# A sandwich layer on eight cores: load order, a norm split over two engines, gate tiles moved to another buffer, and output DMAs moved from SyncE's to ScalarE's queue

**Profile.** How to read it: one execution, slowest core, us unless ns; L and a number is a source line. 1 busy time by engine, 2 the same in 40 slices (tenths; PEclk the granted TensorE clock), 3 DMA queues, 4 the chain that set the end, 5 groups by cost and what they waited for, 6 DMA issues and landing times.

```text
span 3337.4 us, 56955 instructions; the slowest of 8 cores (3322.4 to 3337.4 us)
## 1 busy us (share of the span) xinstructions
PE 3244.2 (97%) x19984; PEld 1702.0 (51%) x19984; DVE 1539.3 (46%) x4293; ACT 974.4 (29%) x1754; POOL 82.5 (2%) x161
## 2 busy tenths in 40 slices
PE   4899999999999999999999999999999999999998
PEld 3765555555555555544444444444644445544443
DVE  5856666666666666631101135301264412324345
ACT  2546666666665666620001010101200001100002
POOL 1000000000000000000000000000000000000000
PEclk8999999999999999999999999999999999999999
DMA  9928556556555655674232575732456423138996
GB/s 162 158 33 112 99 91 114 91 91 103 91 91 96 107 99 99 138 237 137 89 101 89 135 234 152 190 104 85 165 150 177 142 90 115 55 127 275 312 305 232
DMA packets 132036, 456.68 MB, mean 137 GB/s; under 512 B 15152, under 2 KB 58800, under 8 KB 113328
## 3 DMA queue, kind: packets, MB, share of 16 engines
q1 hardware_dynamic: 115296, 307.59, 28.4%
q0 software_dynamic: 16464, 145.44, 28.2%
HBM read 506.14 MB, written 159.38 MB: 199 GB/s over the span
## 4 chain that ended last, share of the span: by engine, by line
PE 91%; DMA 3%; DVE 3%; DVEq 1%; issue 1%; another core or an unknown queue 0%; SPq 0%; ACT 0%; POOL 0%; ACTq 0%; POOLq 0%
PE pb L607 26%; PE pb L551 26%; PE pb L746 24%; PE pb L658 5%; PE pb L642 3%; DVE stx L946 2%; DMA BIG<-xin 1%; PE pb L668 1%; PE pb L636 1%; PE pb L638 1%; PE pb L728 1%; PE pb L755 1%; DMA XREG<-s_y 1%; PE pb L684 1%; PE pb L591 1%
## 5 line engine op out<-in xcount | busy, mean ns | idle before, releaser
L551 PE MATMUL pb<-BIG,WREG 128*128 128x512 bf16 x4096 | 1049.6, 379 | 5.0 <-DMA WREG<-wq 5.0
L746 PE MATMUL pb<-WREG,BIG 128*128 128x512 bf16 x4096 | 908.1, 380 | 3.5 <-DMA WREG<-s_w 3.5
L607 PE MATMUL pb<-WREG,BIG 128*128 128x512 bf16 x4096 | 885.3, 379 | 0.0
L746 PEld LDWEIGHTS pb<-WREG,BIG 128*128 128x128 bf16 x4096 | 401.1, 98 | 487.1 <-issue 7.5
L607 PEld LDWEIGHTS pb<-WREG,BIG 128*128 128x128 bf16 x4096 | 400.4, 98 | 481.5
L551 PEld LDWEIGHTS pb<-BIG,WREG 128*128 128x128 bf16 x4096 | 379.8, 97 | 320.5 <-issue 7.4
L850 ACT ACTIVATE WREG<-pb 128x512 bf16<-128x512 f32 x704 | 415.7, 599 | 281.5 <-PE pb L642 229.2
L1117 DVE BATCH_NORM_STATS2 XREG<-XREG 128x6 f32<-128x512 bf16 x128 | 88.5, 694 | 694.7 <-ACT XREG L885 694.4
L860 ACT COPY XREG<-pb 128x387 f32<-128x387 f32 x512 | 246.6, 482 | 141.7 <-PE pb L658 140.2
L885 ACT CAST XREG<-pb 128x512 bf16<-128x512 f32 x128 | 75.0, 586 | 719.1 <-PE pb L607 718.3
L658 PEld LDWEIGHTS pb<-XREG,WREG 128*128 128x128 bf16 x3072 | 219.1, 98 | 113.8 <-issue 4.3
(11 more groups left out here) (107 smaller groups left out, 1993.0 us busy)
## 6 DMA issues: line engine op xcount, KB each, us to landing
WREG<-s_w SPq DMA_DIRECT2D x296, 512.0 KB, 4.4
WREG<-wq POOLq DMA_DIRECT2D x32, 1024.0 KB, 12.5
s_w<-wo POOLq DMA_DIRECT2D x32, 1024.0 KB, 22.6
s_w<-wb POOLq DMA_DIRECT2D x32, 1024.0 KB, 22.3
y<-XREG SPq DMA_DIRECT2D x64, 512.0 KB, 6.9
BIG<-xin POOLq DMA_DIRECT2D x20, 1024.0 KB, 67.0
s_at<-WREG SPq DMA_DIRECT2D x128, 128.0 KB, 5.6
BIG<-s_at SPq DMA_DIRECT2D x16, 1024.0 KB, 16.1
```

Source lines behind the costliest of these rows:

```text
L551: mm = pe.matmul(bank[:], lhs[:, kt * 128:kt * 128 + 128], BT[:, x0:x0 + 4, kt * 128:kt * 128 + 128], start=(kt == 0), stop=(kt == KT - 1))
L607: mm = pe.matmul(pb[tt][:], RR[:, g, 4 * pc + k, 128 * tt:128 * tt + 128], WP[pc][:, 512 * k:512 * k + 512], start=(pc == 0 and k == 0), s ...
L746: mm = pe.matmul(pb[bank][:], RR[:, 1, 4 * pc + k, 128 * tt:128 * tt + 128], WP[pc][:, 512 * k:512 * k + 512], start=(pc == 0 and k == 0), ...
```

**Old kernel.**

| what | value |
|---|---|
| measured times of three runs, us | 3929.88, 3781.97, 3332.9 |
| time of the profiled execution | 3339.2 us |
| its span on the slowest core (core 7) | 3337.4 us |
| spans of the eight cores | 3322.4 to 3337.4 us |
| TensorE busy | 3244.2 us, 97% of the span |
| VectorE busy | 1539.3 us, 46% |
| ScalarE busy | 974.4 us, 29% |
| GpSimd busy | 82.5 us, 2% |
| TensorE's share of the chain that ended last | 91% |
| last x_norm of the ramp starts | 207.1 us |
| last matmuls with Wk of the ramp start | 220.8 us |

**Task.**

```python
x = x + _layernorm(_L0_attn_ref(_layernorm(x), Wq, Wk, Wv, Wo))     # attention layer
x = x + _layernorm(_L0_ffn_ref(_layernorm(x), W_base, b_base, W_gate, W_thr, b_thr, A_w, B_w))

# _L0_attn_ref: 32 query heads of 128, one K and V head, rope, window 512 in steps of 256
Q = (x @ Wq.T).reshape(B, S, H, DH).transpose(0, 2, 1, 3); K = x @ Wk.T; V = x @ Wv.T
scores = einsum("bhqd,bkd->bhqk", Qw, Kw) * scale
attn = sigmoid(scores); attn = attn / sum(attn)          # windows are blended linearly
return out @ Wo.T

# _L0_ffn_ref: base matrix plus 8 gated rank-16 adapters
base = einsum("bsd,od->bso", x, W_base) + b_base
adapted = softmax(xf @ W_gate.T) - sigmoid(xf @ W_thr + b_thr[0]) * 0.125
w = adapted * (adapted >= 0); w = w / wsum
return base + einsum("ner,ne,eor->no", einsum("nd,erd->ner", xf, A_w), w, B_w) * 2.0
```

**Change tried.** Five things are changed together.

- GpSimd's load order in the ramp: token tile 1 now comes ahead of Wk and Wv, the first head's query weights one tile earlier; SyncE's rope tables wait for tile 6 instead of tile 4.
- The ramp's normalisation is split: VectorE scales columns 0 to 3071, ScalarE columns 3072 to 4095 (`x_scale`), and TensorE waits for ScalarE before the fourth group. From tile 4 on, ScalarE's square root for the next tile comes after the first group's copy, not the second.
- The order of query parts: while tiles 16 to 19 come in, 8 parts run instead of 16; the last stretch has 24 parts, (head, chunk) = (0, 3), (1, 2), (1, 3), instead of 16.
- The gate tiles (`HA` and others) lie in the slot of token tile 0 instead of over the staging buffers, ScalarE's wait for the staging stores is gone, and the reload of tile 0 comes in the middle of pass 0.
- Loads and stores that finish the first half's outputs (`fin_load`, `out_stores`, `tail_load` and the reload into `BT`) are issued by ScalarE's queue instead of SyncE's, without being tied to passes, except the last four tiles' stores. VectorE finishes tiles 0 to 7 in passes 8 to 12 (two, two, two, one, one) instead of passes 9 to 14 (two, two, one, one, one, one).

```diff
--- before.py
+++ after.py
@@ -38,32 +38,30 @@
     return t if t < 16 else t - 4
 
 
+RAMP_PLAN = [(4, 8, [(0, 0)]), (8, 12, [(1, 0)]), (12, 16, [(0, 1), (1, 1)]), (16, 20, [(0, 2)])]
+RAMP_REST = [(0, 3), (1, 2), (1, 3)]
+
+
 def ramp_stream():
     out = []
-    todo = []
-
-    def queries(left):
-        for _ in range(-(-len(todo) // left)):
-            out.append(todo.pop(0))
-
     for r in range(NX):
-        ch = r // 4
+        todo = []
+        for lo, hi, heads in RAMP_PLAN:
+            if lo <= r < hi:
+                parts = [("q", n, i, p) for n, i in heads for p in range(8)]
+                each = len(parts) // (hi - lo)
+                todo = parts[each * (r - lo):each * (r - lo + 1)]
         for k in range(4):
             out.append(("t", r, k))
             if k == 0 and r > 0:
                 out.append(("f", r - 1, 3))
                 if r % 4 == 0:
-                    out.append(("k", ch - 1))
-                    if ch - 1 in QUERY_OF:
-                        todo += [("q", n, QUERY_OF[ch - 1], p) for n in range(RAMPH) for p in range(8)]
+                    out.append(("k", r // 4 - 1))
             elif k > 0:
                 out.append(("f", r, k - 1))
-            span = 8 if ch in (1, 2) else 4
-            pos = (r - 4) % 8 if ch in (1, 2) else r % 4
-            if todo:
-                queries(4 * (span - pos) - k)
+            out += todo[len(todo) * k // 4:len(todo) * (k + 1) // 4]
     out += [("f", NX - 1, 3), ("k", 4)]
-    return out + [("q", n, 3, p) for n in range(RAMPH) for p in range(8)]
+    return out + [("q", n, i, p) for n, i in RAMP_REST for p in range(8)]
 
 
 PIECES = [(n, i) for n in range(H - 2) for i in range(4)]
...
@@ -309,13 +309,13 @@
         B2 = [XREG[:, 20768 + 512 * i:21280 + 512 * i] for i in range(2)]
         HWT = XREG[:, 21792:22816]
         ST8 = XREG[:, 22816:23584].bitcast(F32).rearrange("p (t s) -> p t s", t=8)
-        HA = XREG[:, 0:2192].bitcast(F32).rearrange("p (t s) -> p t s", t=8)
-        HWB = XREG[:, 2192:3216]
-        GZ = XREG[:, 3216:3344].bitcast(F32).rearrange("p (t e) -> p t e", t=8)
-        GM = XREG[:, 3344:3360].bitcast(F32)
-        GT = XREG[:, 3360:3376].bitcast(F32)
-        GS = XREG[:, 3376:3392].bitcast(F32)
-        GI = XREG[:, 3392:3408].bitcast(F32)
+        HA = BIG[:, 0:2192].bitcast(F32).rearrange("p (t s) -> p t s", t=8)
+        HWB = BIG[:, 2192:3216]
+        GZ = BIG[:, 3216:3344].bitcast(F32).rearrange("p (t e) -> p t e", t=8)
+        GM = BIG[:, 3344:3360].bitcast(F32)
+        GT = BIG[:, 3360:3376].bitcast(F32)
+        GS = BIG[:, 3376:3392].bitcast(F32)
+        GI = BIG[:, 3392:3408].bitcast(F32)
         OS = ([XREG[:, 16384 + 2048 * i:18432 + 2048 * i].bitcast(F32) for i in range(2)]
               + [XREG[:, 2048 * i:2048 * i + 2048].bitcast(F32) for i in range(2)])
 
@@ -328,7 +328,7 @@
             sp.dma_start(out=ident[:], in_=ident_in.ap()).then_inc(s_id, 16)
             for dst, src in ((mask_sb, mask_in), (al_sb, al_in), (bthr_sb, bthr)):
                 sp.dma_start(out=dst[:], in_=src.ap()).then_inc(s_const, 16)
-            sp.wait_ge(x_ld[4], 16)
+            sp.wait_ge(x_ld[6], 16)
             sp.dma_start(out=COS, in_=cos_in.ap()).then_inc(s_tab, 16)
             sp.dma_start(out=SS, in_=ss_in.ap()).then_inc(s_tab, 16)
 
@@ -417,38 +417,18 @@
             for g in range(2):
                 if g == 0:
                     sp.wait_ge(t2_pe, 32)
-                    for tt in range(8):
+                    for tt in range(1, 8):
                         a_load(1, tt)
                 for p, (pg, c, tiles, banks) in enumerate(F_PASS):
                     if pg != g:
                         continue
-                    if p == 8:
-                        for b in range(2):
-                            sp.wait_ge(y_st[b], 16 * 8)
-                        sp.wait_ge(yn_dv, 16)
-                        fin_load(sp, 0)
                     for pc in range(8):
+                        if p == 0 and pc == 4:
+                            sp.wait_ge(t3_pe, 1)
+                            a_load(1, 0)
                         if pc == 4 and g == 0 and 1 <= c <= 4:
                             y_store(8 + 2 * c - 2)
                             y_store(8 + 2 * c - 1)
-                        if p in (10, 11) and pc in (1, 5):
-                            k = 2 * (p - 10) + pc // 5
-                            out_stores(sp, k)
-                            fin_load(sp, k + 1)
-                        if 12 <= p <= 15 and pc == 2:
-                            out_stores(sp, p - 8)
-                            if p < 15:
-                                fin_load(sp, p - 7)
-                            else:
-                                tail_load(sp, 0)
-                                tail_load(sp, 1)
-                        if F_SETB <= p < F_SETB + 4 and pc == 2:
-                            tt = p - F_SETB
-                            out_stores(sp, 8 + tt)
-                            sp.wait_ge(fin_dv, 8 + tt + 1)
-                            if tt < 2:
-                                tail_load(sp, tt + 2)
-                            sp.dma_start(out=BT[:, tt, :], in_=s_y.ap()[12 + tt]).then_inc(yb_ld[tt], 16)
                         if p < F_LAST:
                             w_load(128 + 8 * p + pc + 8)
                     if g == 0:
@@ -493,13 +473,14 @@
                              in_=src.ap()[2 * (u % 32):2 * (u % 32) + 2]).then_inc(pc_ld, 16)
 
             x_load(0)
+            x_load(1)
             gp.dma_start(out=wk_sb, in_=wk.ap()).then_inc(kv_ld, 16)
             gp.dma_start(out=wv_sb, in_=wv.ap()).then_inc(kv_ld, 16)
-            for r in (1, 2, 3, 4):
+            for r in (2, 3):
                 x_load(r)
             wq_load(0)
-            x_load(5)
-            x_load(6)
+            for r in (4, 5, 6):
+                x_load(r)
             wq_load(1)
             for r in range(7, 16):
                 x_load(r)
@@ -567,6 +548,8 @@
                     sl = slot_of(TILE_ORDER[r])
                     if grp == 0:
                         pe.wait_ge(xn_dv, r + 1)
+                    if grp == 3:
+                        pe.wait_ge(xn_ac, r + 1)
                     if x >= 2:
                         pe.wait_ge(tx_ac, x - 1)
                     for k in range(8):
@@ -806,7 +789,14 @@
                     ac.wait_ge(r_dv, ri - 1)
                 ac.copy(QB[ri % 2], pb[ROPE_BANK[key]][:]).then_inc(r_ac, 1)
 
+            def x_scale(r):
+                t = BT[:, slot_of(TILE_ORDER[r]), 3072:4096]
+                ac.wait_ge(rn_dv, r + 1)
+                ac.activation(t, t, AF.Identity, scale=rnx[r % 2][:, 0:1],
+                              bias=rnx[r % 2][:, 1:2]).then_inc(xn_ac, 1)
+
             x_sqrt(0)
+            x_scale(0)
             for ev in RAMP:
                 if ev[0] == "t":
                     r, grp = ev[1], ev[2]
@@ -814,8 +804,11 @@
                     sl = slot_of(TILE_ORDER[r])
                     ac.wait_ge(tx_pe, x + 1)
                     ac.copy(BT[:, sl, 1024 * grp:1024 * grp + 1024], pbt[2 + x % 2]).then_inc(tx_ac, 1)
-                    if grp == 1 and r + 1 < NX:
-                        x_sqrt(r + 1)
+                    if r + 1 < NX:
+                        if grp == (1 if r < 3 else 0):
+                            x_sqrt(r + 1)
+                        if grp == 3:
+                            x_scale(r + 1)
                 elif ev[0] == "k":
                     ch = ev[1]
                     r_copy(("k", ch))
@@ -911,10 +904,6 @@
                         for grp in range(4):
                             if TURN_COPY[g, tt + 1, grp] == "ac":
                                 turn_copy(g, tt + 1, grp)
-                    if tt == 0:
-                        for st in range(8):
-                            ac.wait_ge(a_st[st], 16 * 8 * (2 + g))
-                        ac.wait_ge(bs_dv, 64 * (2 + g))
                     gate_copy(g, tt)
                     if tt == 4:
                         gate_exp(g, 0)
@@ -924,9 +913,23 @@
                     for c in range(4):
                         y_sqrt(8 + 2 * c)
                         y_sqrt(8 + 2 * c + 1)
+            for b in range(2):
+                ac.wait_ge(y_st[b], 16 * 8)
+            ac.wait_ge(yn_dv, 16)
+            for k in range(8):
+                fin_load(ac, k)
+                out_stores(ac, k)
+            tail_load(ac, 0)
+            tail_load(ac, 1)
             ac.wait_ge(mv_dv, 4)
             mv4 = mv8[:, 0:8].rearrange("p (t k) -> p t k", t=4)
             ac.activation(sd8[:, 0:4], mv4[:, :, 1:2].squeeze(2), AF.Sqrt, bias=eps_sb[:]).then_inc(sd_ac, 1)
+            for tt in range(4):
+                out_stores(ac, 8 + tt)
+                ac.wait_ge(fin_dv, 8 + tt + 1)
+                if tt < 2:
+                    tail_load(ac, tt + 2)
```

(42 more changed lines are left out.)

**Outcome.** Run time went down by 0.5%.

The changed kernel took 0.995 times the time of the kernel before, 95% interval 0.9936 to 0.9964: half a per cent faster, where 3317 us against 3332.9 us, 0.9952, had been forecast. Executions in which four or all eight cores were held at a lower clock, as happens with either kernel, are left out of all comparisons. Of the eleven that remain of the changed kernel, eight took 3312.8 to 3317.3 us, 3314.3 in the median. The other three took 3332.5 to 3336.3 us and are in the ratio all the same; without them it is about 0.994. The other two have no trace; by their mean clocks, one had cores 4 and 5 at 0.986 and one had cores 2 and 3 at 0.983.

What follows compares the result with a forecast made beforehand. TensorE, busy 97% of the span, was taken to bound the kernel except early in the ramp, where loads and VectorE feed it. 7 + 5.6 + 3.5 = 16 us, from 3332.9 to about 3317 us, range 3304 to 3331 us.

Steps and rivals of the forecast that it cites:

- The ramp gains 2 us by the split: Ramp: the split takes 0.34 us off VectorE's 1.35 us per tile, over six tiles 2 us.
- the load order, forecast at nothing: Ramp, loads up to tile 7: the same bytes are moved ahead of it in either order, so no gain.
- The wait of 5.0 us for query weights goes: End of ramp: two queries, not one, follow the first weight buffer's release, so TensorE's 5.0 us wait goes.
- The gate stages lose 5.6 us of waiting: Two gate stages: ScalarE's wait for the staging stores goes, which costs TensorE 5.6 us.
- The weight ring is no longer held: Second half: weight loads no longer queue behind output reloads, so TensorE's 3.5 us wait goes.
- The tail behind the last matmul is unchanged: Tail after the last matmul: no change in its time.
- The way to the other side that was named: Passes 8 to 10: doubled reload times delay VectorE's bias adds some 12 us each, about 3355 us; no own chance.

**Why the prediction was right, and which of its terms were too small.**

The prediction took 16 us off a kernel whose TensorE is 97% busy, in three terms: 7 us in the ramp (2 us from splitting the norm, 5 us from a wait for query weights), 5.6 us in two gate stages, 3.5 us from a weight load. Direction and mechanism were right, and the time lies in the forecast range; every term was too small, and a loss at the end was missed. That the measured ratio, 0.995 (0.9936 to 0.9964), is almost the forecast 0.9952 is luck. Eight of eleven executions took 3312.8 to 3317.3 us where those of the kernel before had mostly taken 3332 to 3338 us, about 20 us less; three longer ones, in which two or more cores ran at a lower clock for a while, bring the ratio back to 0.995.

**The main cause.** The change takes away waits of TensorE, no work of it. On the slowest core before it waited 5.0 us for query weights, 5.6 us for ScalarE in the gate stages and 3.5 us for a weight piece, 14.1 us; behind the ramp the changed kernel has no wait over 1.1 us. But these waits cost more than their length. On that core the attention took 1209.1 us and then 1202.5, the gate stages with their passes 519.7 and then 511.2, the last passes 466.6 and then 460.0: 21.7 us for 14.1 us of waits. (The rest of this core's change is 7.8 us won in the ramp and 4.3 us lost at the end.)

Nearly all of the surplus is clock. Behind the 3.5 us wait the granted clock was 0.50 over 2.3 us of matmuls, then 0.68 for 5 us in which 18 matmuls started instead of 25; half of 2.3 and 0.32 of 5 make 2.7 of the 3.1 us between 6.6 and 3.5. Behind the longer gate wait it was 0.50 for 4.9 us, which makes 2.5 us, and behind the wait for query weights 0.72 for 5 us, 1.4 us. The clock doesn't fall behind every wait. With the old query order alone put back, a wait of 1.7 us cost 1.8 us at a clock of 1.00, one of 4.9 us cost 7.8 us. With the outputs' DMAs alone put back on SyncE's queue, a wait of 2.5 us on one core cost 4.3 us, with the clock at 0.61 and 0.71 behind it, and one of 2.8 us on another core cost 2.9 us, with the clock at 1.00. The prediction added up waits and left out what comes behind them, and that is the step by which its terms came out too small.

**Which part gives what.** Undone one at a time in the changed kernel, the parts cost: queue of the outputs (with the passes in which VectorE finishes them) 10.3 us, place of the gate tiles 6.6 us, order of the query parts 3.8 us, split of the norm 1.6 us, load order 0.7 us, earlier square root nothing. They add up to 23 us, near the 20 that all of them bring. The 1.6 and the 0.7 us are inside the spread of the changed kernel's own times; the starts of the first score matmul, 2.4 and 1.4 us later, show them better.

- *The ramp gains 2 us by the split.* Right for the split: without it the first score matmul started 2.4 us later on average, though VectorE's scaling of a tile fell from 1.35 to 1.08 us only, 0.27 us and not the quarter, 0.34 us, that was reckoned. But the whole ramp up to that matmul became 5.8 us shorter (232.6 to 226.8 us, averages of eight cores and, after, of the six other than 4 and 5), and the load order, forecast at nothing because the same bytes come ahead of tile 7, gives 1.4 us of it. Tile 1 ahead of Wk and Wv ends ScalarE's wait for its statistics inside tile 0, 7.4 us for TensorE, at the price of a wait for Wv of 8.2 us instead of 2.0. TensorE's waits up to 222 us are 52.5 us in either order on the core read, so that this exchange is what gives the 1.4 us is not shown. The remaining 2 us (5.8 less 2.4 and 1.4) appear only with parts together and weren't separated.
- *The wait of 5.0 us for query weights goes, because two queries, not one, now run behind the release of the first weight buffer.* Right, and worth 6.6 us on that core; with the old query order alone put back, all eight cores waited again, 1.7 to 4.9 us. On core 3 the wait was 1.5 us and worth 1.6 us; three more cores had the same attention time within 0.3 us.
- *The gate stages lose 5.6 us of waiting.* Right, and worth 8.5 us on that core; with the gate tiles alone put back over the staging buffers, the waits were back, 3.0 to 5.8 us, and cost 3.5 to 9.1 us.
- *The weight ring is no longer held, 3.5 us.* The mechanism was right: with the outputs back on SyncE's queue that queue stood 79.6 us behind VectorE's additions, against 37.1 us, and TensorE waited up to 7.8 us for weights. The size was far off: 6.6 us on the slowest core before, and 10.3 us for the kernel when this part alone was undone. With the other waits gone this one was longer, not shorter: 2.5 to 7.8 us on the eight cores, in one or two parts, against 0.4 to 5.3 us before. Not all of the 10.3 us is this wait, though: all eight cores then also had a gap of 0.6 to 3.0 us in the second gate stage, which neither the kernel before nor the changed one has and whose cause stays open.
- *The tail behind the last matmul is unchanged.* Not quite: before it was 16.1 to 18.8 us, 17.3 on average; after, on six cores (all but 4 and 5), 17.8 to 20.7, 19.0 on average, so 1.7 us were given back. On core 3, with 20.7 us, the chain that ended last goes three times over the landing of an output store whose buffer is wanted again, two of them here (start us, us, what):

```profile
3292.51 6.15 DMA y<-XREG
3298.75 1.24 DVE XREG L1182
3300.05 6.26 DMA y<-XREG
```

Before, the same core's chain had two of them, of 4.86 and 4.23 us. What makes these stores land later stays open: with the outputs back on SyncE's queue the tails were 17.9 to 19.3 us, and with the new queue kept and only the old query order put back they were 16.7 to 18.4 us, 17.4 on average, as before. So the queue isn't shown to be it.

**The way to the other side that was named** (reloads that compete with the weights become slower and hold VectorE) did happen, without its price. On core 3 the reloads took 11.8 us from issue to landing before and 18.4 after (medians; the last column):

```profile
XREG<-s_y SPq DMA_DIRECT2D x12, 1024.0 KB, 11.8
```

```profile
XREG<-s_y ACTq DMA_DIRECT2D x12, 1024.0 KB, 18.4
```

and VectorE waited for them 101.4 us between 2830 and 3290 us instead of 33.8. The weight loads beside them, from 2860 to 3290 us, stayed at 9.7 us before and 9.6 after (medians; 11.3 with the outputs' DMAs back on SyncE's queue), and VectorE, which is busy 46% of the span, had the time: TensorE never waited for its additions. By the Trainium skill, "DMA: Bandwidth & Descriptors", section "Queues, rings and completion order", each DMA engine takes turns between the queues that have work, packet by packet. The trace fits that, though it doesn't show the turns themselves: the 1 MB transfers on the second queue took half as long again, the 512 KB ones on the first didn't.

**What to carry to other kernels.**

In a kernel whose TensorE is over 95% busy, list its few waits by stage and core, and price them at about one and a half times their length, since the matmuls behind a wait can run at the lower clock. That is a mean: here single waits of 2.5 to 5 us cost between their own length and nearly twice as much, and those under 2 us little more than themselves (1.5 us cost 1.6, 1.7 us cost 1.8). Loads that TensorE needs should not share a program-ordered queue with transfers that wait for another engine: move the latter, even if they become slower, as long as the engine that waits for them has room. And take parts of a change out one by one before keeping all: two of these six brought less than 1 us. What a part costs when it is undone can hold something that the old kernel never had, as the gap in the gate stage here, so compare stages and not only times.

**What the runs showed of the hardware that was not expected.**

**The two cores of a pair differ, and not always the same one is slower.** In the profiled execution of before, one core of each pair 0-1, 2-3, 4-5 and 6-7 took 3333.8 to 3337.4 us and the other 3322.4 to 3325.4. With the old query order alone put back the same four cores (1, 2, 4, 7) had an attention of 1208.6 to 1210.3 us and their partners 1204.3 to 1204.5, by when the query weights landed (waits of 4.3 to 4.9 us and of 1.7 to 1.8). It is no fixed core: in two executions of before, cores 0 and 1 took 3320.1 and 3332.3 us in one and 3329.0 and 3318.1 in the other. The Trainium skill, "HBM Reference", section "Specifications (TRN2)", says that the two cores of a pair share the bandwidth of their memory; that the partner's loads caused the later landing was not tried.

**A third clock.** In the profiled execution of after, cores 4 and 5 were granted 0.81 from about 100 to 260 us, which is neither 1.2 nor 2.4 GHz, and core 5 came to its first score matmul at 244.9 us instead of 226.8. Its window at 200 us, and that of core 3:

```profile
200.00:210.00 10.00, 10.00 (x123) 8.31 (x121) 1.46 (x3) 6.98 (x8) 0.00 (x0) 0.81 0.01 2
```

```profile
200.00:210.00 10.00, 10.00 (x106) 6.87 (x104) 3.38 (x8) 4.66 (x6) 0.00 (x0) 1.00 0.01 2
```

(The counts differ because core 5 is still at short matmuls there.) The Trainium skill, "TensorE: Matmul & The Clock Gate", section "Seeing it yourself", knows such a level, 13/16, as a current limit of a whole die. The value agrees; here only cores 4 and 5 of their die had it, and cores 6 and 7 were granted 1.00 over the same 160 us. It cost these two cores 18 us in the ramp and 2.9 us in the attention. The level was read in this execution alone. Two more of the eleven of the changed kernel had cores at a mean of 0.983 to 0.986, as had one of the kernel before (cores 4 and 5 at 0.982 and 0.981, 3366.1 and 3367.2 us) and none of the 28 of the experiments, whose cores were all at 0.993 or more. So it isn't put down to the change, but that the change has no part in it isn't shown either.
